# Two layer 1 groups, then four layer 2 groups in turn on TensorE: the order of a two-layer CIN kernel

## The chip, the cores and the metric

The kernel runs on one core of a Trainium2 chip. The metric is the device time of one execution in microseconds, and lower is better. Engines: TensorE (PE) multiplies matrices, VectorE (DVE), ScalarE (ACT) and GpSimd (POOL) do element-wise work, SyncE (SP) issues most DMAs.

## The reference

The input is x of 1024 samples, 64 fields and 32 embedding columns; a column of all samples and embeddings has N = 32,768 entries. Two layers of a compressed interaction network follow, in fp32:

```python
def _cin_layer(x0, hidden, W, b, n_fields, h_prev):
    Wr = W.reshape(W.shape[0], n_fields, h_prev)
    z = jnp.einsum('ofh,bef,beh->boe', Wr, x0, hidden) + b[:, None]
    return jax.nn.relu(z)
x0 = jnp.transpose(x, (0, 2, 1))
z1 = _cin_layer(x0, x0, W1, b1, F, F)            # 128 outputs
direct1, nxt = (z1[:, :H1, :], z1[:, H1:, :])
hidden1 = jnp.transpose(nxt, (0, 2, 1))
z2 = _cin_layer(x0, hidden1, W2, b2, F, H1)      # 64 outputs
out = jnp.concatenate([direct1, z2], axis=1)
return jnp.sum(out, axis=-1)                     # (1024, 128)
```

So each of the N entries needs all products of two of its 64 fields, weighted by W1, and then all products of a field with one of 64 hidden values, weighted by W2.

## The kernel before

**Tiling.** The N entries are cut in NCH = 32 chunks of CH = 1024 (two halves of 512, the width of a PSUM bank). Products of rows are made 128 partitions at a time: a "fine" tile holds x shifted by one of 8 small rotations (4 tiles of 128 partitions, x_fine, three chunks deep), a "coarse" tile holds x or the hidden values rotated by a multiple of 8. One coarse tile times the four fine tiles gives four product tiles, a *group*. Layer 1 needs L1G = 4 groups for a chunk (numbered q = 0 to 127, NQ = 128) and the squares of the fields; it uses the symmetry of x times x, so the two halves of W1 are added first (stage, sum_weights). Layer 2 needs L2G = 8 groups for a chunk (g = 0 to 255, NG = 256).

**A layer 1 group.** ScalarE copies the coarse tile into PSUM (copy1, coarse_ps, two buffers). VectorE multiplies it with four fine tiles in one instruction (group1, pairs1, two buffers, 4096 columns). ScalarE rounds each of the four tiles to the short format fp32r (round_high, high1, HIGHS = 4 tiles), and GpSimd subtracts to get what is left (rest, low1). For q < EARLY = 5 the fourth rest is made on VectorE (early_rest). TensorE then does three fp32r matmuls for each tile and half, 24 a group: high by w1_hi, high by w1_lo and low by w1_hi, into z1 (group1, L374). The last of the chunk's 16 tiles ends it. ScalarE reads z1 (read_direct for the summed outputs, read_hidden for h_base, which layer 2 uses), and VectorE sums over the embedding (reduce1).

**A layer 2 group.** The hidden tile for g comes from h_base by a rotating DMA into h_coarse (three buffers, HC = 3, rotate_hidden on SyncE, two DMAs each); ScalarE copies it into PSUM (copy2), VectorE multiplies (group2, pairs2, PAIRS2 = 3 buffers). In odd groups, and in all behind the last layer 1 group, GpSimd makes the fourth product tile (help2, L259), and VectorE's instruction has 3072 columns (L313). TensorE does 8 fp32 matmuls of 64 output rows a group, two column tiles of the array side by side, and each is two records in the trace (L387, 16 records a group), into the single bank z2. read_z2 and reduce2 end a chunk.

**Order.** Each engine runs one list, written out by hand, and semaphores count. Step q holds group1(q) and the two layer 2 groups g = 2q - 10 and 2q - 9 (LAG = 10: layer 2 runs some chunks of work behind layer 1). TensorE's list is: squares (L357, when q is the first of a chunk), group1(q), the two group2. VectorE's, ScalarE's and GpSimd's lists follow the same steps. In the first four steps VectorE also adds the two halves of W1 (L276, L279) and makes w1_lo (L285), and ScalarE w1_hi. ScalarE issues the loads of W1 and W2. SyncE issues, in this order in each step, the rotations, the fine loads of a later chunk and the coarse load for q + 3. The step after which a bank or buffer is free is a wait in front of the instruction that fills it; a wait blocks all that stands behind it in that list.

**The end of the run.** Every eighth chunk, two transposes turn the sums (turn, L398, bank z_out), ScalarE copies them (copy_out), SyncE stores them. Behind the last group1 twelve layer 2 groups remain; eight are of the last chunk, whose hidden values come from that very group1. A rotated tile for g is fetched when the buffer of g - 3 is free, for the help of GpSimd as well (rotate_hidden waits for copied and helped_made).

Of the kernel before, what the change touches and what calls it, by code (L numbers as in the profile page):

```python
# [4 lines left out]
B, F, E = 1024, 64, 32  # L5
# [20 lines left out]
LAST_Q = (NG - 1 + LAG) // 2  # L26
# [3 lines left out]
HIGHS = 4  # L30
# [6 lines left out]
EARLY = LAG // 2  # L37


def first_g(q):  # L40
    return 2 * q - LAG


def groups_of(q):
    return [g for g in (first_g(q), first_g(q) + 1) if 0 <= g < NG]


def seq1(q):
    return q + min(max(first_g(q), 0), NG)


def seq2(g):
    return min((g + LAG) // 2 + 1, NQ) + g


def is_helped(g):
    return g % 2 == 1 or g > first_g(NQ - 1)
# [11 lines left out]
def cin_program(nc, xT, w1t, w2t, small, y):  # L69
# [7 lines left out]
    with ctx:  # L77
# [21 lines left out]
        relus = sb("relus", [P, 2, HALF])  # L99
        sums = sb("sums", [P, 2, NCH, NB])  # L100
# [11 lines left out]
        z2 = ctx.enter_context(nc.psum_tensor("z2", [P, HALF], fp32))  # L112
        z_out = ctx.enter_context(nc.psum_tensor("z_out", [P, 2, P], fp32))
# [4 lines left out]
        hc_ready = [sem(f"hc_ready{k}") for k in range(HC)]  # L118
        w1_loaded = [sem(f"w1_loaded{q}") for q in range(L1G)]
# [33 lines left out]
        def rests_before(q):  # L153

            return q * NA - min(q, EARLY)

        def hc_index(g):
            return (g // L2G) * (L2G - 1) + g % L2G - 1

        @block.sync  # L160
        def _(sp):
# [23 lines left out]
            def rotate_hidden(last):  # L185

                b = last % L2G
                if b == 0 or last < -3:
                    return
                g = last + (HC if b + HC < L2G else HC + 1)  # L190
                if g >= NG:
                    return
# [22 lines left out]
            load_coarse(1)  # L215
            load_coarse(2)
            for q in range(LAST_Q + 1):
                if q < 2:
                    load_fine(1, 2 * q, 2)
                elif q == 3:  # L220
                    load_fine(2, 0, 2)
                elif 3 < q < 6:
                    load_fine(2, q - 2, 1)
                rotate_hidden(first_g(q))
                rotate_hidden(first_g(q) - 1)
                if q % L1G == 1 and q >= 9:
                    load_fine(q // L1G + 1, 0, 2)
                elif q % L1G > 1 and q >= 9:
                    load_fine(q // L1G + 1, q % L1G, 1)
                load_coarse(q + XC + 1)  # L230
                if q % (L1G * GRP) == 14 and q > 14:
                    store((q - 14) // (L1G * GRP) - 1)
# [4 lines left out]
        def _(pool):  # L237
# [5 lines left out]
            def rest(q, a):  # L243
                t = q * NA + a
                if q < EARLY and a == NA - 1:
                    return
# [4 lines left out]
            def help2(g):  # L251
# [6 lines left out]
                coarse = h_base[:] if g % L2G == 0 else h_coarse[:, hc_index(g) % HC]  # L258
# [3 lines left out]
            for q in range(LAST_Q + 1):  # L262
                if q < NQ:
                    for a in range(NA):
                        rest(q, a)
                for g in groups_of(q):
                    help2(g)

        @block.vector
        def _(dve):  # L270
            def sum_weights(q):
                dve.wait_ge(w1_loaded[q], 16)
                k = 0
                if q == L1G - 1:

                    nc.vector.tensor_tensor(stage[F:P, q, 0, k], stage[F:P, q, 0, k], stage[F:P, q, 1, k],  # L276
                                            ALU.add).then_inc(w1_summed, 1)
                    k = 1
                nc.vector.tensor_tensor(stage[:, q, 0, k:NA], stage[:, q, 0, k:NA], stage[:, q, 1, k:NA],  # L279
                                        ALU.add).then_inc(w1_summed, 1)  # L280

            def split_weights(q):
                dve.wait_ge(w1_hi_made, q + 1)
                k = q * NA
                nc.vector.tensor_tensor(w1_lo[:, k:k + NA], stage[:, q, 0], w1_hi[:, k:k + NA].bitcast(fp32),  # L285
# [30 lines left out]
            def reduce1(c):  # L316
                dve.wait_ge(direct_made, c + 1)
                nc.vector.reduce_sum(sums[:, 0, c, :], relus[:, 0, :].rearrange("p (b e) -> p b e", e=E),
                                     AX_X).then_inc(reduced1, 1)

            def reduce2(c):
                dve.wait_ge(z2_read, c + 1)
                nc.vector.reduce_sum(sums[:, 1, c, :], relus[:, 1, :].rearrange("p (b e) -> p b e", e=E),
                                     AX_X).then_inc(reduced2, 1)

            def early_rest(q):
                t = q * NA + NA - 1
                dve.wait_ge(hi_made, t + 1)
                nc.vector.tensor_tensor(low1[:, q % PAIRS1, NA - 1], pairs1[:, q % PAIRS1, NA - 1],  # L329
                                        high1[:, t % HIGHS].bitcast(fp32), ALU.subtract).then_inc(early_lo_made, 1)  # L330

            for q in range(LAST_Q + 1):
                if q < L1G:
                    sum_weights(q)
# [4 lines left out]
                if 0 < q <= EARLY:  # L339
                    early_rest(q - 1)  # L340
                if q % L1G == 2 and q >= 10:
                    reduce2((q - 10) // L1G)
                for g in groups_of(q):
# [231 lines left out]
```

## Time and profile before

| | before |
|---|---|
| median of 3 runs (lowest to highest) | 1721.53 us (1719.69 to 1724.11) |
| the profiled execution, its own time | 1720.57 us |
| its span, first to last instruction | 1718.8 us |
| TensorE busy | 1671.0 us (97%) |
| VectorE busy | 1592.9 us (93%) |
| ScalarE busy | 1064.3 us (62%) |
| GpSimd busy | 1516.6 us (88%) |
| mean granted TensorE clock | 0.996 |

The time of the execution is 1.8 us longer than its span. The busy shares say which engine can be the bound; the timeline of an engine says what it waits for and how far apart its instructions start. Matmul durations overlap (one starts before the record of the last one ends), so distances between starts are read and not durations. The granted clock is 1.00 nearly everywhere; it is lower in the first 120 us, where TensorE has waits.

### The profile page before, as it was taken

The numbers are of one execution on the slowest core, as the hardware profiler recorded it, in microseconds if no ns is written. First come the engines' busy times: TensorE is split into PE (matmuls) and PEld (weight loads), VectorE is DVE, ScalarE is ACT, GpSimd is POOL, SyncE is SP. The second block draws the span as 40 slices with busy tenths as digits, with TensorE's granted clock in tenths as the row PEclk, the third lists the DMA queues.
The fourth block names the chain that finished last, engine by engine and source line by source line (L and its number), as shares of the span: only waits on it lengthen the run. The fifth ranks groups of instructions, "written<-read, shape, count | busy, mean of one in ns | idle before, by whom it ended". The sixth has DMA issues, their size and how long they took to land.

```text
span 1718.8 us, 19606 instructions
## 1 busy us (share of the span) xinstructions
PE 1671.0 (97%) x7304; PEld 863.8 (50%) x7304; DVE 1592.9 (93%) x465; ACT 1064.3 (62%) x1129; POOL 1516.6 (88%) x646
## 2 busy tenths in 40 slices
PE   4799999999999999999999999999999999999997
PEld 2455555555555554554554555555555555455552
DVE  6799999999999999999999999999999999999985
ACT  4666566666566666566666566666666666666642
POOL 5798999998998988998989988989999989999983
PEclk9899999999999999999999999999999999999999
DMA  9645676656666656766656766656766556766532
GB/s 239 145 120 140 167 170 149 148 141 143 169 164 154 147 138 145 175 158 155 144 135 147 181 153 156 143 136 150 184 148 155 138 135 163 178 149 150 124 77 62
DMA packets 77825, 256.71 MB, mean 149 GB/s; under 512 B 14497, under 2 KB 15649, under 8 KB 77601
## 3 DMA queue, kind: packets, MB, share of 16 engines
q1 hardware_dynamic: 76864, 252.24, 61.2%
q10 hardware_dynamic: 864, 3.21, 0.7%
q8 instruction: 57, 0.93, 0.2%
q14 instruction: 40, 0.32, 0.1%
HBM read 137.43 MB, written 0.52 MB: 80 GB/s over the span
## 4 chain that ended last, share of the span: by engine, by line
PE 87%; DVE 5%; issue 2%; DMA 2%; POOL 1%; ACT 1%; SPq 0%; ACTq 0%; DVEq 0%; POOLq 0%
PE z L387 48%; PE z L374 38%; DVE pairs L304 3%; PE z L357 2%; DVE pairs L313 1%; DMA x_fine<-xT 1%; POOL low L248 1%; DMA pairs<-w1t 1%; ACT high L466 0%; POOL pairs L259 0%; DVE pairs L279 0%; DVE low L329 0%; DMA h_coarse<-h_base 0%; SPq L200 0%; ACT h_base L476 0%
## 5 line engine op out<-in xcount | busy, mean ns | idle before, releaser
L248 POOL TENSOR_TENSOR low<-pairs,high 128x1024 fp32r<-128x1024 f32 x507 | 1204.1, 2398 | 170.5 <-ACT high L466 168.7
L313 DVE TENSOR_TENSOR pairs<-x_fine,coarse_ps 128x3072 f32<-128x3072 f32 (+1 forms) x256 | 988.3, 3863 | 83.4 <-PE z L387 43.3
L387 PE MATMUL z<-pairs,w 128*64 128x512 f32 x4096 | 906.7, 595 | 6.0 <-DVE pairs L313 5.2
L466 ACT ACTIVATE high<-pairs 128x1024 fp32r<-128x1024 f32 x512 | 526.8, 1048 | 344.4 <-DVE pairs L304 335.4
L304 DVE TENSOR_TENSOR pairs<-x_fine,coarse_ps 128x4096 f32<-128x4096 f32 x127 | 560.7, 4415 | 15.7 <-DMA x_fine<-xT 5.9
L387 PEld LDWEIGHTS z<-pairs,w 128*64 128x64 f32 x4096 | 282.9, 137 | 564.9 <-issue 553.8
L374 PE MATMUL z<-high,w_hi 128*128 128x512 f32 x1024 | 417.8, 408 | 20.8 <-POOL low L248 18.5
L374 PE MATMUL z<-high,w_lo 128*128 128x512 f32 x1024 | 402.4, 393 | 0.0
L374 PE MATMUL z<-low,w_hi 128*128 128x512 f32 x1024 | 400.6, 391 | 0.0
L259 POOL TENSOR_TENSOR pairs<-x_fine,h_coarse 128x1024 f32<-128x1024 f32 x132 | 318.0, 2410 | 18.4 <-ACT coarse_ps L459 15.3
L459 ACT ACTIVATE coarse_ps<-h_coarse 128x1024 f32<-128x1024 f32 x224 | 228.2, 1020 | 92.4 <-DVE pairs L313 63.7
L374 PEld LDWEIGHTS z<-high,w_hi 128*128 128x128 f32 x1024 | 193.6, 189 | 164.0 <-issue 108.4
L445 ACT ACTIVATE coarse_ps<-x_coarse 128x1024 f32<-128x1024 f32 x128 | 131.0, 1023 | 152.9 <-DVE pairs L313 146.6
L374 PEld LDWEIGHTS z<-low,w_hi 128*128 128x128 f32 x1024 | 193.7, 189 | 42.0
L374 PEld LDWEIGHTS z<-high,w_lo 128*128 128x128 f32 x1024 | 194.2, 190 | 35.0
L476 ACT ACTIVATE h_base<-z,small_sb 64x1024 f32<-64x1024 f32 x64 | 71.1, 1111 | 1.6
L434 ACT ACTIVATE squares<-x_fine 64x512 f32<-64x512 f32 x64 | 40.4, 631 | 37.4 <-DMA x_fine<-xT 36.6
L357 PE MATMUL z<-squares,small_sb 64*128 64x512 f32 x128 | 38.0, 671 | 15.6 <-ACT squares L434 11.8
L484 ACT ACTIVATE relus<-z,small_sb 64x512 f32<-64x512 f32 x64 | 43.2, 675 | 5.8 <-PE z L374 5.4
L459 ACT ACTIVATE coarse_ps<-h_base 128x1024 f32<-128x1024 f32 x32 | 32.3, 1010 | 0.0
L357 PEld LDWEIGHTS z<-squares,small_sb 64*128 64x128 f32 x128 | 10.1, 192 | 40.4 <-issue 40.4
L492 ACT ACTIVATE relus<-z,small_sb 128x512 f32<-128x512 f32 x32 | 22.1, 690 | 10.6 <-PE z L387 9.9
(19 smaller groups left out, 78.7 us busy)
## 6 DMA issues: line engine op xcount, KB each, us to landing
h_coarse<-h_base SPq DMA_DIRECT2D x448, 256.0 KB, 3.7
x_coarse<-xT SPq DMA_DIRECT2D x256, 256.0 KB, 4.8
x_fine<-xT SPq DMA_DIRECT2D x128, 256.0 KB, 4.6
x_fine<-xT SPq DMA_DIRECT2D x64, 512.0 KB, 7.0
pairs<-w1t ACTq DMA_DIRECT2D x4, 512.0 KB, 12.2
w<-w2t ACTq DMA_DIRECT2D x1, 1024.0 KB, 22.4
y<-y_sb SPq DMA_DIRECT2D x8, 64.0 KB
small_sb<-small ACTq DMA_DIRECT2D x1, 65.0 KB, 6.1
```

What stands on the lines that cost most here:

```text
L248: nc.gpsimd.tensor_tensor(low1[:, q % PAIRS1, a], pairs1[:, q % PAIRS1, a], high1[:, t % HIGHS].bitcast(fp32), ALU.subtract).then_inc(lo_m ...
L259: nc.gpsimd.tensor_tensor(pairs2[:, g % PAIRS2, NA - 1], x_fine[:, (g // L2G) % FINE, NA - 1], coarse, ALU.mult).then_inc(helped_made, 1)
L304: nc.vector.tensor_tensor(pairs1[:, q % PAIRS1], x_fine[:, c % FINE], spread(s), ALU.mult).then_inc(pairs_made, 1)
L313: nc.vector.tensor_tensor(pairs2[:, g % PAIRS2, 0:n], x_fine[:, c % FINE, 0:n], spread(s, n), ALU.mult).then_inc(pairs_made, 1)
L357: mm = nc.tensor.matmul(z1[:, h, :], diag[F * h:F * h + F, :], squares[F * h:F * h + F, :], start=True, stop=False)
L374: mm = nc.tensor.matmul(z1[:, h, :], w[:, k * NA + a, :], p[:, h * HALF:(h + 1) * HALF], start=False, stop=(k == L1G - 1 and a == NA - 1 a ...
L387: mm = nc.tensor.matmul(z2[F * h:F * h + F, :], w2[:, NA * b + a, :], pairs2[:, g % PAIRS2, a, h * HALF:(h + 1) * HALF], start=(b == 0 and ...
L445: nc.scalar.activation(coarse_ps[:, s % 2], x_coarse[:, q % XC], ACT.Copy).then_inc(copied, 1)
L459: nc.scalar.activation(coarse_ps[:, s % 2], source, ACT.Copy).then_inc(copied, 1)
L466: nc.scalar.activation(high1[:, t % HIGHS], pairs1[:, q % PAIRS1, a], ACT.Copy).then_inc(hi_made, 1)
L476: nc.scalar.activation(h_base[F * h:F * h + F, :], z1[H1:O1].rearrange("p h n -> p (h n)"), ACT.Relu, bias=b1_sb[H1:O1]).then_inc(hidden_m ...
L484: rd = nc.scalar.activation(relus[F * h:F * h + F, 0, :], z1[0:H1, h, :], ACT.Relu, bias=b1_sb[0:H1])
```

## The change

TensorE's list is now: for k = 0, 1, ... squares (k even), group1(2k) and group1(2k + 1), then four layer 2 groups g = 4k - 10 to 4k - 7 (burst2). The other lists follow: VectorE makes the two layer 1 products of k, then the last layer 2 product of burst k - 1, then the first three of burst k. SyncE, GpSimd and ScalarE have the same shape, with ScalarE's copies of coarse tiles and its roundings interleaved. Besides:

- z2 has two banks, one for odd and one for even chunks; the transposes' output z_out and the weight sums lie in the same two banks, so there are new waits (y_copied before a chunk's first layer 2 group, reduced1 and reduced2 before the reads, which share one relus buffer now).
- High tiles: six instead of four.
- The two halves of W1 are added by TensorE, as two matmuls by the identity for each q of the first four, into w1_sum; ScalarE rounds from there and VectorE takes the difference. The loads of W1 and W2 are issued later, between ScalarE's other work.
- In the first five q one or two rests (instead of one) are made on VectorE; the first three roundings start as soon as their own product is there.
- The seven rotated tiles of the last chunk go into pairs1, which is free by then, all in a row (rotate_last), and no longer through h_coarse.

The core of the diff:

```diff
-HIGHS = 4
+HIGHS = 6
...
-EARLY = LAG // 2
...
+EARLY = 5
+
+
+def pool_rests(q):
+
+    return NA if q >= EARLY else NA - 1 - q % 2
+
+
+def burst2(k):
+
+    return [g for g in range(4 * k - LAG, 4 * k - LAG + 4) if 0 <= g < NG]
+
+
+def part2(k, j):
+
+    return [g for g in burst2(k) if (g + LAG) % 4 == j]
...
-        z2 = ctx.enter_context(nc.psum_tensor("z2", [P, HALF], fp32))
-        z_out = ctx.enter_context(nc.psum_tensor("z_out", [P, 2, P], fp32))
+        z2 = ctx.enter_context(nc.psum_tensor("z2", [P, 2, HALF], fp32))
+
+        w1_sum = [z2[:, k].rearrange("p (a o) -> p a o", a=NA) for k in range(2)]
+
+        z_out = z2[:, (GRP - 1) % 2, 0:2 * P].rearrange("p (k o) -> p k o", k=2)
...
+            def rotate_last():
+
+                sp.wait_ge(hidden_made, 2 * NCH)
+                for g in range(LAST_G + 1, NG):
+                    b = g % L2G
+                    for u in range(2):
+                        sp.dma_start(rotated(g)[F * u:F * u + F],
+                                     h_base[8 * b:8 * b + F, :]).then_inc(last_ready[b - 1], 16)
...
+            for k in range(LAST_K + 2):
+                for a in range(NA + 1):
+                    if a == 2:
+                        for g in part2(k - 1, 3):
+                            help2(g)
+                    if a < NA and 2 * k < NQ:
+                        rest(2 * k, a)
+                for a in range(NA + 1):
+                    if a == 4:
+                        for j in range(3):
+                            for g in part2(k, j):
+                                help2(g)
+                    if a < NA and 2 * k < NQ:
+                        rest(2 * k + 1, a)
...
+            for k in range(LAST_K + 2):
+                step1(2 * k)
+                step1(2 * k + 1)
+                for g in part2(k - 1, 3):
                     group2(g)
-                if q % L1G == 0 and 0 < q <= NQ:
-                    reduce1(q // L1G - 1)
-            reduce2(NCH - 1)
+                for j in range(3):
+                    for g in part2(k, j):
+                        group2(g)
+                if k % 2 == 0 and 2 <= k <= 2 * NCH:
+                    reduce1(k // 2 - 1)
+                if k % 2 == 1 and k >= 5:
+                    reduce2((k - 5) // 2)
...
+            def sum_weights(q):
+
+                pe.wait_ge(w1_loaded[q], 16)
+                if q >= 2:
+                    pe.wait_ge(w1_lo_made, q - 1)
+                out = w1_sum[q % 2]
+                nc.tensor.matmul(out, ident[:], stage[:, q, 0], start=True, stop=False)
...
-                if b == 0 and c > 0:
-                    pe.wait_ge(z2_read, c)
+                if b == 0 and c > 1:
+
+                    pe.wait_ge(z2_read, c - 1)
+                    if c > GRP:
+                        pe.wait_ge(y_copied, (c - 1) // GRP)
...
+            for k in range(LAST_K + 1):
+                if 2 * k < NQ:
+                    if k % 2 == 0:
+                        squares1(k // 2)
+                    for q in range(2 * k, 2 * k + 2):
+                        if q + 1 < L1G:
+                            sum_weights(q + 1)
+                        group1(q)
+                if k % (2 * GRP) == 3 and k > 3:
+                    turn(k // (2 * GRP) - 1)
+                if k == 2:
                     pe.wait_ge(w2_loaded, 16)
-                    pe.wait_ge(ident_made, 1)
-                for g in groups_of(q):
+                for g in burst2(k):
                     group2(g)
...
+            for k in range(2, LAST_K + 2):
+                u, v = 2 * k, 2 * k + 1
+                if k % (2 * GRP) == 5 and k > 5:
+                    copy_out(k // (2 * GRP) - 1)
+                if u < NQ:
+                    round_high(u, 0)
+                for g in part2(k - 1, 3):
+                    copy2(g)
+                if u < NQ:
+                    round_high(u, 1)
+                if u < NQ:
+                    round_high(u, 2)
+                if u < NQ:
+                    round_high(u, 3)
+                for g in part2(k, 0):
+                    copy2(g)
+                if k % 2 == 0 and u <= NQ:
+                    read_direct(k // 2 - 1)
+                if k % 2 == 0 and u <= NQ:
+                    read_hidden(k // 2 - 1)
+                if k % 2 == 1 and k >= 5:
+                    read_z2((k - 5) // 2)
+                if k % 2 == 0 and u < NQ:
+                    square(k // 2)
+                if u < NQ:
+                    round_high(v, 0)
+                for g in part2(k, 1):
+                    copy2(g)
+                if u < NQ:
+                    round_high(v, 1)
+                for g in part2(k, 2):
+                    copy2(g)
+                if u < NQ:
+                    round_high(v, 2)
+                copy1(u + 2)
+                if u < NQ:
+                    round_high(v, 3)
+                copy1(v + 2)
```

## Rows read from the trace of the kernel before

**Rows 1.** The page, part 1: busy time, share of the span, instructions

```profile
PE 1671.0 (97%) x7304; PEld 863.8 (50%) x7304; DVE 1592.9 (93%) x465; ACT 1064.3 (62%) x1129; POOL 1516.6 (88%) x646
```

**Rows 2.** Stretch table: us, PE, PEld, DVE, ACT, POOL busy, clock, DMA share, GB/s

```profile
84.12:1664.96 1580.84, 1579.99 (x6959) 819.01 (x6958) 1501.81 (x426) 1006.45 (x1066) 1443.04 (x612) 1.00 0.62 150
```

**Rows 3.** TensorE's timeline, one step: start, us, engine, line, operation, count

```profile
816.28 0.50 PE L374 MATMUL z<-high,w_hi 128*128 128x512 f32 x1
...
816.85 0.39 PE L374 MATMUL z<-low,w_hi 128*128 128x512 f32 x1
...
821.62 0.39 PE L374 MATMUL z<-low,w_hi 128*128 128x512 f32 x1
821.94 7.09 PE L387 MATMUL z<-pairs,w 128*64 128x512 f32 x32
828.96 0.50 PE L374 MATMUL z<-high,w_hi 128*128 128x512 f32 x1
```

**Rows 4.** TensorE's timeline, the squares at a chunk's beginning

```profile
841.64 1.13 PE L357 MATMUL z<-squares,small_sb 64*128 64x512 f32 x4
```

**Rows 5.** TensorE's timeline, behind the last layer 1 block; idle before in brackets

```profile
1664.96 13.95 PE L387 MATMUL z<-pairs,w 128*64 128x512 f32 x64
1679.71 13.95 PE L387 MATMUL z<-pairs,w 128*64 128x512 f32 x64 [0.79 <-ACT relus L492]
1695.28 7.09 PE L387 MATMUL z<-pairs,w 128*64 128x512 f32 x32 [1.62 <-DVE pairs L313]
1705.99 7.09 PE L387 MATMUL z<-pairs,w 128*64 128x512 f32 x32 [3.63 <-DVE pairs L313]
```

**Rows 6.** VectorE's timeline: two 4096-column products in a row, two of 3072

```profile
816.30 4.41 DVE L304 TENSOR_TENSOR pairs<-x_fine,coarse_ps 128x4096 f32<-128x4096 f32 x1
820.63 4.42 DVE L313 TENSOR_TENSOR pairs<-x_fine,coarse_ps 128x4096 f32<-128x4096 f32 x1
...
1681.65 6.61 DVE L313 TENSOR_TENSOR pairs<-x_fine,coarse_ps 128x3072 f32<-128x3072 f32 x2
```

**Rows 7.** Groups by line and form: count, busy us, mean ns, idle before

```profile
L476 ACT ACTIVATE h_base<-z,small_sb 64x1024 f32<-64x1024 f32 x64 | 71.1, 1111 | 1.6
L484 ACT ACTIVATE relus<-z,small_sb 64x512 f32<-64x512 f32 x64 | 43.2, 675 | 5.8 <-PE z L374 5.4
L434 ACT ACTIVATE squares<-x_fine 64x512 f32<-64x512 f32 x64 | 40.4, 631 | 37.4 <-DMA x_fine<-xT 36.6
L318 DVE TENSOR_REDUCE sums<-relus 128x16 f32<-128x512 f32 x32 | 21.7, 679 | 3.2 <-ACT relus L484 3.2
```

**Rows 8.** GpSimd's timeline: four rests in a row

```profile
1652.58 9.42 POOL L248 TENSOR_TENSOR low<-pairs,high 128x1024 fp32r<-128x1024 f32 x4
```

**Rows 9.** The rotated tiles (h_coarse): their DMAs' landing times

```profile
DMA to landing us min/median/max: 2.9/3.7/7.0
```

**Rows 10.** VectorE's timeline in the start: weight sums, alone and beside GpSimd

```profile
5.46 0.69 DVE L279 TENSOR_TENSOR pairs<-pairs 128x512 f32<-128x512 f32 x1 [5.46 <-DMA pairs<-w1t]
...
27.57 1.21 DVE L329 TENSOR_TENSOR low<-pairs,high 128x1024 fp32r<-128x1024 f32 x1
28.71 2.88 DVE L279 TENSOR_TENSOR pairs<-pairs 128x512 f32<-128x512 f32 x1
...
37.91 2.37 DVE L276 TENSOR_TENSOR pairs<-pairs 64x128 f32<-64x128 f32 x1
```

**Rows 11.** TensorE's timeline in the start: the first blocks and their waits

```profile
22.09 0.77 PE L374 MATMUL z<-high,w_hi 128*128 128x512 f32 x1 [8.20 <-POOL low L248]
...
49.06 0.79 PE L374 MATMUL z<-high,w_hi 128*128 128x512 f32 x1 [2.16 <-DVE low L329]
...
63.17 2.08 PE L357 MATMUL z<-squares,small_sb 64*128 64x512 f32 x4 [3.79 <-issue]
```

**Rows 12.** Stretch table (columns: rows 2) behind a wait; DMA, first 40 us

```profile
49.10:52.20 3.10, 3.10 (x7) 2.43 (x8) 0.08 (x1) 2.22 (x4) 3.10 (x2) 0.50 0.24 45
...
DMA packets 2732, 9.57 MB, mean 239 GB/s; under 512 B 412, under 2 KB 540, under 8 KB 2604
```

More of the change, by code:

```diff
@@ L118, in cin_program @@
         hc_ready = [sem(f"hc_ready{k}") for k in range(HC)]
+        last_ready = [sem(f"last_ready{b}") for b in range(1, L2G)]
         w1_loaded = [sem(f"w1_loaded{q}") for q in range(L1G)]
@@ L151, in fine_count, with early_before, rotated, rotated_ready @@
             return 96 * (c // FINE) + (0, 64, 96)[c % FINE]
-        def rests_before(q):
-            return q * NA - min(q, EARLY)
+        def early_before(q):
+            return sum(NA - pool_rests(k) for k in range(min(q, EARLY)))
         def hc_index(g):
             return (g // L2G) * (L2G - 1) + g % L2G - 1
+        def rotated(g):
+            if g < LAST_G:
+                return h_coarse[:, hc_index(g) % HC]
+            return pairs1[:, (g % L2G - 1) // NA, (g % L2G - 1) % NA]
+        def rotated_ready(engine, g):
+            if g < LAST_G:
+                engine.wait_ge(hc_ready[hc_index(g) % HC], 32 * (hc_index(g) // HC + 1))
+            else:
+                engine.wait_ge(last_ready[g % L2G - 1], 32)
         @block.sync
@@ L214, in _ @@
                                  x_rows(xT, 2 * a + u, 0)).then_inc(first_fine[a], 16)
[L215 to L232, printed above, removed]
+            for q in range(1, 4):
+                load_coarse(q)
+            load_fine(1, 0, 2)
+            for k in range(LAST_K + 2):
+                for g in part2(k - 1, 3):
+                    rotate_hidden(g)
+                if k == 2:
+                    for g in range(-HC, 0):
+                        rotate_hidden(g)
+                if k % 2 == 1 and k > 1:
+                    load_fine((k + 1) // 2, 2, 1)
+                for g in part2(k, 0):
+                    rotate_hidden(g)
+                if k % 2 == 1 and k > 1:
+                    load_fine((k + 1) // 2, 3, 1)
+                for j in range(1, 3):
+                    for g in part2(k, j):
+                        rotate_hidden(g)
+                if 2 * k == NQ:
+                    rotate_last()
+                load_coarse(2 * k + 4)
+                if k == 0:
+                    load_fine(1, 2, 2)
+                elif k % 2 == 0:
+                    load_fine(k // 2 + 1, 0, 2)
+                load_coarse(2 * k + 5)
+                if k % (2 * GRP) == 5 and k > 5:
+                    store(k // (2 * GRP) - 1)
             store(NCH // GRP - 1)
@@ L339, in _ @@
                 if 0 < q <= EARLY:
[L340 to L343, printed above, removed]
[L344 to L347 removed]
+                    early_rests(q - 1)
+            for k in range(LAST_K + 2):
+                step1(2 * k)
+                step1(2 * k + 1)
+                for g in part2(k - 1, 3):
+                    group2(g)
+                for j in range(3):
+                    for g in part2(k, j):
+                        group2(g)
[3 more added lines that the diff above has]
+                    reduce2((k - 5) // 2)
         @block.tensor
@@ L537, in _ @@
-            read_z2(NCH - 1)
+            act.wait_ge(small_loaded, 16)
+            for a in range(NA):
+                round_high(0, a)
+                if a == 1:
+                    load_w1(1)
+            copy1(1)
+            round_w1(0)
+            load_w1(2)
+            for q in range(1, L1G):
+                round_w1(q)
+                round_high(q, 0)
+                round_high(q, 1)
+                copy1(q + 1)
+                round_high(q, 2)
+                round_high(q, 3)
+                if q == 1:
+                    load_w1(3)
+                if q == 2:
+                    act.dma_start(w2[:], w2t).then_inc(w2_loaded, 16)
```

167 lines of the change are left out of this document (70 added, 97 removed).

## The prediction

> **What bounds the kernel now.** I read the page's busy shares first [rows 1]. TensorE is busy 97% of the span, VectorE 93%, GpSimd 88%: three engines stand close together, so a saving on TensorE counts only as far as the other two can follow. The stretch table [rows 2] then gives the middle: from 84.12 us (the first layer 2 matmul) to 1664.96 us (the first layer 2 matmul behind the last layer 1 block) TensorE is busy 1579.99 of 1580.84 us, so it alone sets the pace there. Ahead of it and behind it stand stalls [rows 5, 11]. So the change is to be priced in three parts: start, middle, end.
>
> What busy TensorE does with its time is in its timeline [rows 3]. One step, from 816.28 to 828.96, is 12.68 us: 24 layer 1 matmuls, then 32 records for two layer 2 groups. Within layer 1, starts lie 0.227 us apart (from 816.85 to 821.62 are 21 intervals, 4.77 us); 24 of them are 5.45 us. For layer 2 the four-group burst at the end [rows 5] has one block of 64 records lasting 13.95 us where 32 last 7.09 us, so two groups more cost 6.86 us, 3.43 us a group. 5.45 + 6.86 = 12.31 us, and the step takes 12.68: **0.37 us** is neither kind of work. It sits at the changes of kind: 0.32 us from the last layer 1 start to the first layer 2 start where 0.227 is usual, 0.57 us over the first two intervals of layer 1 where 0.45 is, and the rest about the first layer 2 records. The chunk's squares add 1.06 us (a block of 1.13, whose last 0.07 overlap what follows, [rows 4]).
>
> The page "TensorEngine Tiling (Array Packing)" of the Trainium skill, section Key Properties, says that a change of tiling mode drains TensorE. Layer 1 uses the whole array and layer 2 two column tiles, and the 0.37 us fits that; by that rule the cost goes with the number of changes.
>
> **The change, part by part.** *Alternations.* Layer 1 blocks that are followed by layer 2 were 123 (q = 5 to 127); with two q to a burst they are 62 (k = 2 to 63), so the middle loses 61 x 0.37 = 22.6 us. No matmul goes. Bounds: nothing (the 0.37 belongs to every group and not to the change), and 22.6. I take 22.6, of which 0.4 falls in the start below and 22.2 in the middle; the 64-record block at full pace is the nearest row.
>
> *Can VectorE follow?* TensorE wants a burst every 2 x 12.68 - 0.37 = 25.0 us, and 1.06 more each second time, mean 25.53. VectorE has for it two layer 1 products, four layer 2 products (two of 4096, two of 3072 columns) and one reduction. A 4096 takes 4.41 us, but starts lie 4.33 apart (816.30 to 820.63), a 3072 needs 3.26 (two in 6.61, less 0.08 of overlap), a reduction 0.68 less such an overlap, 0.6 [rows 6, 7]: 4 x 4.33 + 2 x 3.26 + 0.6 = 24.45 us. There is a loop: the product for the second q of the next burst may start only when TensorE has finished that buffer, at the end of its layer 1 block (about 0.25 us later by the handover), and 24.45 us of work lie behind it before the same wait comes again. It fits in 25.0 with 0.3 to 0.5 us left. With plain durations (25.0) it would just not, so this is thin. I set TensorE's end of layer 1 at 0. VectorE: second product to 4.6, fourth group of the running burst to 7.9 (TensorE needs it at 10.3), then groups for the next burst to 12.2, 15.5, 19.8, the reduction, and the first product to 24.7. TensorE reaches the next layer 2 burst at 25.0, with three groups ready: no starving.
>
> *Can GpSimd follow?* Eight rests and two helps at 2.36 us (four in 9.42, [rows 8]) are 23.6 us of 25.0. It starts on a burst's tiles at 0.9 after the first product ends, 25.9 on my clock, does the fourth group's help in third place, and ends the eighth rest at 47.4. With four high tiles the seventh and eighth rounding would wait for TensorE's third and fourth tile; with six they wait only for its first and second, at 40.6 and 42.0. TensorE wants the eighth low tile at 39.0 + 7 x 1.36 = 48.6. Margin 1.2 us; four high tiles would eat it. After that comes the other help (49.8).
>
> *ScalarE* has slack but a strict order. In every second burst the reads of z1 (2 x 0.68 and 2 x 1.11) and the squares (2 x 0.63) stand between the copies for the first and second layer 2 group [rows 7]: 29.8 + 1.0 + 1.4 + 2.3 + 1.3, one rounding, one copy end at 37.7, where VectorE wants the copy at 37.2. A stall of 0.5 us, in the burst that is 1.06 us longer anyway, so it costs nothing; without that cover it would cost 15 us.
>
> *SyncE* issues the same DMAs in another order. The tight one: it waits for the help of the second group (49.8) before it rotates the tile whose copy ScalarE wants at 54.8. Two issues and a landing of 3.7 us (2.9 to 7.0, [rows 9]) give 54.2. Behind that wait stand the other rotation, two coarse loads and the next fine loads, which have more than 10 us.
>
> *z2 in two banks* takes ScalarE's read of z2 out of TensorE's path. The one wait on it that the end shows is 0.8 us at 1678.9 [rows 5]; elsewhere it is hidden already. The transposes move with the same cost (0.2 us each), and wait for a reduction that ends some 5 us before they are due.
>
> *The end.* After its last layer 1 block TensorE had stalls of 0.79, 1.62 and 3.63 us between four blocks [rows 5], waiting for rotated tiles that come one behind another through three buffers. Now the seven are rotated at once into free tiles: hidden values are there at 3.9 us after the last layer 1 matmul, 14 issues of 0.6 us and a landing end at 17 to 20, and the first is wanted at about 20. VectorE needs 3.26 us for a group where TensorE needs 3.43. All three stalls go: -6.0 us. The last 5.7 us (reduce, transpose, copy, store) stay.
>
> *The start.* The weight sums leave VectorE, which works without a pause there: 2.88 us for the third, 2.37 for the first piece of the fourth [rows 10], some 9 us for the last three. TensorE does them instead, eight fp32 matmuls of 512 columns, each two records; from 64 records in 13.95 us [rows 5], 0.43 for two, that is 0.9 us each at the full clock and twice that at 1.2 GHz, 1.7 to 3.4 us for a q. From 49.06 on, behind a wait of 2.16 us, the granted clock is 0.50, 1.2 GHz in place of 2.4, and 3.1 us hold 7 layer 1 matmuls where 14 would fit; the first one at 22.09 is as long [rows 11, 12]. The sum, its rounding (0.6) and split (0.7) come ahead of layer 1 of each of the first four q. Loading W1 now begins behind ScalarE's first copy, at about 7 us and not at 0.7, behind 2.6 MB of x; at the 239 GB/s of the first 40 us [rows 12] I get the first sum near 20 us and layer 1 at 24.7, 2.6 us later than the 22.1 of now. After it a q costs a product (4.4), a split (0.8), one or two rests on VectorE (1.2 to 2.4) and a last tile (1.5), 8.4 us in the mean where now it is 9.3 (from 22.1 to 59.4, where the wait of 3.79 us before 63.17 begins, for four). So the fourth ends at 55.6, not 59.4. The reads of z1 wait for four roundings ahead of them, and the squares stand behind them (now they are done before): TensorE goes on at 62.8 and not at 65.2. q = 4 and 5 run nearly without stall to 75.2 (now 84.1), then group 0. But group 1 stands behind the products of q = 6 and 7 in VectorE's queue, ready at 83.1: a new wait of 4.5 us, and 1.2 GHz again behind it, at a cost of about 1.6 us, eight matmuls by 0.2, as at 49.06 [rows 12]. Layer 1 of q = 6, 7 to 99.2, groups 2 to 5 to 113.1. The kernel of now reaches that point at 84.12 + 7.02 + 2 x 12.68 = 116.5. So -3.4 us; bounds -8 (all loads early, no cold matmul) and +7 (each of the four sums 1.7 us later).
>
> **The sum,** against the profiled execution: 113.1; then 120 layer 1 blocks of 5.45 (654.0), 250 groups of 3.43 (857.5), 60 pairs of changes of 0.37 (22.2), 30 squares (31.8), transposes 0.6, small stalls as now 1.0; end 5.7. Together 1685.9 us of span, against 1718.8. The execution's own time is 1.8 us above its span, and the median of the runs 1.0 above that execution: 1688.7, say **1689 us**, 1.9% faster.
>
> **Rivals.** *A: the 0.37 us is not the price of a change of kind,* for example a cost of each group's first weight load. For it: the first layer 2 loads also look odd. Against it: the 64-record block is uniform across four groups. Then 22.2 us stay away: 1711.
> *B: ScalarE's order becomes the bound (the slower side).* Place: every second burst, where a late rotation holds ScalarE, and the z1 reads and squares stand behind it. If that rotation lands in 7.0 us and not 3.7, the copy comes 2.7 us late; with the 0.5 of above and 1.6 us of slack (1.06 of squares, 0.5 of VectorE), 1.6 us are left each time, 30 times: +50, 1739. It decides from a loss of 1.3 us, a landing of about 6.7 us. For it: the slack of VectorE is thin, and the slowest rotation of now does land in 7.0. Against: the median landing [rows 9], and DMA engines busy only 0.62 of the middle [rows 2].
> *C: the start gives nothing back.* VectorE's early rests rise from 5 to 7, each with two inputs in SBUF. An add of 512 columns took 2.88 us beside GpSimd and 0.69 us alone, one of 64 x 128 2.37 us [rows 10]. If the six that lie on the chain each lose up to 1.7 us, +10: 1699. Against: by my working GpSimd has finished when most of them start, and the five of now took 1.2 us each.
> The page "GPSIMD Engine Reference" of the Trainium skill, in its table of specifications, names contention between VectorE and GpSimd for instructions with two SBUF inputs; the 2.88 against 0.69 us agrees.
>
> **How the numbers follow.** Forecast 0.60 (1680 to 1697), C 0.11 (1694 to 1704), A 0.12 (1700 to 1712), B 0.10 (1720 to 1745), VectorE's loop a little too long so that most is given back 0.07 (1708 to 1724). The range 1679 to 1712 leaves out B, most of the last and a little below. What a measurement can tell from no change is about 0.3%, 1716 to 1727. Faster: 0.60 + 0.11 + 0.12 + half of the last = 0.86; same 0.05; slower 0.09.
>
> **What the changed profile would show.** A layer 1 block of 48 matmuls with one gap of 0.32 us behind it and starts of four groups 25.0 us apart; TensorE without idle time from about 113 us on; no stall after the last layer 1 block; VectorE's idle time before the second layer 1 product, released by TensorE. Wrong it would be if TensorE waited for lows or products in each burst, if ScalarE waited for rotated tiles in every second one, or if layer 1 began after 28 us.

## The result: a quarter of the forecast gain, and the profile after

| | before | after |
|---|---|---|
| median of 6 runs (lowest to highest) | 1721.69 us (1719.69 to 1724.54) | 1713.28 us (1710.27 to 1714.69) |
| ratio, 95% interval | | 0.9948 (0.9938 to 0.9959) |
| span of the profiled execution | 1718.8 us | 1708.5 us |

Faster by 8 us where 32 were forecast, and just above the forecast's range. The profiled executions differ by 10.3 us of span. From the squares of chunk 2 to those of chunk 31 a chunk takes 51.80 us in the mean (114.74 to 1616.92, 29 chunks), and 51.85 us in the kernel before (116.50 to 1620.20). So the middle, where 22.2 us were forecast, gives 1.5 us in all; the start gives 1.8 us and the end 7.0 us. The page of the changed kernel has the same busy shares as [rows 1]:

```profile
PE 1662.0 (97%) x7322; PEld 871.8 (51%) x7322; DVE 1580.9 (93%) x462; ACT 1055.6 (62%) x1129; POOL 1508.9 (88%) x644
...
L543 ACT ACTIVATE coarse_ps<-h_coarse 128x1024 f32<-128x1024 f32 x217 | 220.2, 1015 | 200.3 <-DMA h_coarse<-h_base 191.4
```

The second line (costliest groups: busy us, mean ns, idle before and what ended it) says where to look: ScalarE stands 191 us waiting for rotated hidden tiles, 32 times, against 27.8 us before: once a chunk for 5.4 to 6.7 us, and 12.2 us at the end. ScalarE has slack, so the 191 us are no loss by themselves. The timelines show what they reach, in one of the slower chunks. TensorE, two bursts and the odd burst's gap (start, us, operation, count, idle before):

```profile
800.63 13.95 PE L471 MATMUL z<-pairs,w 128*64 128x512 f32 x64
814.52 0.50 PE L455 MATMUL z<-high,w_hi 128*128 128x512 f32 x1
...
825.06 0.50 PE L455 MATMUL z<-high,w_hi 128*128 128x512 f32 x1 [0.71 <-POOL low L308]
...
826.65 13.95 PE L471 MATMUL z<-pairs,w 128*64 128x512 f32 x64
840.53 1.13 PE L423 MATMUL z<-squares,small_sb 64*128 64x512 f32 x4
841.59 0.50 PE L455 MATMUL z<-high,w_hi 128*128 128x512 f32 x1
...
852.69 13.96 PE L471 MATMUL z<-pairs,w 128*64 128x512 f32 x64
866.58 0.50 PE L455 MATMUL z<-high,w_hi 128*128 128x512 f32 x1
```

The undisturbed burst is as forecast: 841.59 to 866.58 is 24.99 us. The one before, 814.52 to 840.53, takes 26.01: TensorE waits 0.71 us for the low tile with index 7, the last of the eight, and loses 0.3 us more at the restart. Both with the squares: 52.06 us a chunk where 51.06 were forecast and [rows 3, 4] give 4 x 12.68 + 1.06 = 51.8 for the kernel before. TensorE has such a wait 18 times in 30 chunks, of 0.2 to 0.7 us; in the mean a chunk loses 0.7 us. VectorE, ScalarE and SyncE in the same stretch:

```profile
806.06 10.94 DVE L370 TENSOR_TENSOR pairs<-x_fine,coarse_ps 128x3072 f32<-128x3072 f32 x3
819.22 4.42 DVE L370 TENSOR_TENSOR pairs<-x_fine,coarse_ps 128x4096 f32<-128x4096 f32 x1 [2.21 <-ACT coarse_ps L543]
...
818.16 1.03 ACT L543 ACTIVATE coarse_ps<-h_coarse 128x1024 f32<-128x1024 f32 x1 [6.65 <-DMA h_coarse<-h_base]
...
801.31 1.11 SPq L241 DMA_DIRECT2D h_coarse<-h_base  x2
802.46 1.73 SPq L223 DMA_DIRECT2D x_coarse<-xT  x2
804.29 1.28 SPq L215 DMA_DIRECT2D x_fine<-xT  x2
805.62 1.24 SPq L223 DMA_DIRECT2D x_coarse<-xT  x2
810.14 1.12 SPq L241 DMA_DIRECT2D h_coarse<-h_base  x2
811.30 1.24 SPq L215 DMA_DIRECT2D x_fine<-xT  x2
```

In the odd burst VectorE stands still for 2.21 us in front of the third group's product. Its copy waits for a tile whose rotation SyncE issued at 810.14 and which lands at 818.1: 8 us, where the median of before was 3.7 [rows 9]. The stretch table (us; PE, PEld, DVE, ACT, POOL busy; clock; DMA share; GB/s) has the reason:

```profile
788.00:802.00 14.00, 14.00 (x64) 9.75 (x62) 13.22 (x6) 7.32 (x9) 13.22 (x6) 1.00 0.26 59
802.00:806.00 4.00, 4.00 (x22) 1.41 (x20) 4.00 (x1) 4.00 (x5) 3.02 (x2) 1.00 0.90 224
806.00:810.00 4.00, 4.00 (x21) 1.29 (x18) 4.00 (x3) 3.74 (x5) 4.00 (x2) 1.00 1.03 232
810.00:814.00 4.00, 4.00 (x22) 1.29 (x18) 4.00 (x2) 1.50 (x2) 4.00 (x3) 1.00 1.05 230
814.00:818.00 4.00, 4.00 (x19) 2.91 (x16) 3.00 (x1) 0.00 (x0) 4.00 (x3) 1.00 1.01 230
...
822.00:828.00 6.00, 5.29 (x25) 3.07 (x25) 6.00 (x3) 1.09 (x2) 5.36 (x3) 1.00 0.08 18
```

From 802 to 822 us the DMA engines are full at some 230 GB/s, just before and behind it nearly idle; the mean over the middle is 0.64, and it was 0.62 in [rows 2]. From the wait for GpSimd's last help of the even burst (801.2) on, SyncE issues a rotation, coarse, fine and coarse tiles, 2.6 MB up to 806.9; then, behind a wait for GpSimd's next help, the late rotation at 810.1 and 2.1 MB in all up to 815.9. The chain of work that ended last goes through that DMA:

```profile
807.72 2.35 POOL pairs L319
...
810.66 7.47 DMA h_coarse<-h_base
...
819.12 1.05 ACT high L553
...
820.24 1.88 POOL low L308
...
825.06 1.65 PE z L455 x6
```

ScalarE's list is strict: behind the late copy stand the roundings for the last two tiles of layer 1, GpSimd makes their low parts from 820.24 on, and TensorE wants them.

### The profile page after: what moved, and what is told of

Read it like the earlier page. It is cut to its first block, busy times and chain, and to the rows that moved or that the text cites. A ratio compares the mean times of both kernels' runs of the same rounds, so it can differ in the third digit from the quotient of the medians.

```text
span 1708.5 us, 19702 instructions
## 1 busy us (share of the span) xinstructions
PE 1662.0 (97%) x7322; PEld 871.8 (51%) x7322; DVE 1580.9 (93%) x462; ACT 1055.6 (62%) x1129; POOL 1508.9 (88%) x644
## 4 chain that ended last, share of the span: by engine, by line
PE 25%; DVE 18%; issue 15%; ACT 14%; DMA 12%; POOL 11%; SPq 4%; ACTq 0%; DVEq 0%
PE z L471 14%; DVE pairs L361 13%; PE z L455 10%; POOL low L308 8%; ACT high L553 7%; DMA x_fine<-xT 6%; DMA h_coarse<-h_base 6%; DVE pairs L370 4%; ACT coarse_ps L543 4%; POOL pairs L319 4%; SPq L241 2%; ACT squares L519 2%; SPq L215 1%; DVE sums L377 1%; ACT h_base L564 1%
## 5 line engine op out<-in xcount | busy, mean ns | idle before, releaser
L370 DVE TENSOR_TENSOR pairs<-x_fine,coarse_ps 128x3072 f32<-128x3072 f32 (+1 forms) x256 | 977.8, 3862 | 83.5 <-ACT coarse_ps L543 75.7
L471 PE MATMUL z<-pairs,w 128*64 128x512 f32 x4096 | 894.4, 594 | 4.3 <-DVE pairs L370 4.3
L471 PEld LDWEIGHTS z<-pairs,w 128*64 128x64 f32 x4096 | 288.8, 137 | 576.8 <-issue 560.2
L361 DVE TENSOR_TENSOR pairs<-x_fine,coarse_ps 128x4096 f32<-128x4096 f32 x127 | 555.8, 4414 | 17.5 <-PE z L455 10.8
L543 ACT ACTIVATE coarse_ps<-h_coarse 128x1024 f32<-128x1024 f32 x217 | 220.2, 1015 | 200.3 <-DMA h_coarse<-h_base 191.4
L319 POOL TENSOR_TENSOR pairs<-x_fine,h_coarse 128x1024 f32<-128x1024 f32 x125 | 299.3, 2394 | 6.2 <-PE z L471 4.2
L384 DVE TENSOR_REDUCE sums<-relus 128x16 f32<-128x512 f32 x32 | 21.7, 679 | 6.8 <-ACT relus L584 6.8
```

The costliest lines, as they stand in the source:

```text
L319: nc.gpsimd.tensor_tensor(pairs2[:, g % PAIRS2, NA - 1], x_fine[:, (g // L2G) % FINE, NA - 1], coarse, ALU.mult).then_inc(helped_made, 1)
L361: nc.vector.tensor_tensor(pairs1[:, q % PAIRS1], x_fine[:, c % FINE], spread(s), ALU.mult).then_inc(pairs_made, 1)
L370: nc.vector.tensor_tensor(pairs2[:, g % PAIRS2, 0:n], x_fine[:, c % FINE, 0:n], spread(s, n), ALU.mult).then_inc(pairs_made, 1)
L471: mm = nc.tensor.matmul(z2[F * h:F * h + F, c % 2], w2[:, NA * b + a, :], pairs2[:, g % PAIRS2, a, h * HALF:(h + 1) * HALF], start=(b == 0 ...
L543: nc.scalar.activation(coarse_ps[:, s % 2], source, ACT.Copy).then_inc(copied, 1)
```

## The experiments

Theory Q: the changed kernel issues its loads in a heap, so one rotated tile a chunk is late, and that alone takes 22 us. Rival V: VectorE's and GpSimd's lists, 24.5 us of work for 25.0, are the bound, and the late tile only fills a pause.

**Four edits of the changed kernel.** The first moves two loads:

```diff
-                if k % 2 == 1 and k > 1:
-                    load_fine((k + 1) // 2, 2, 1)
                 for g in part2(k, 0):
                     rotate_hidden(g)
                 if k % 2 == 1 and k > 1:
+                    load_fine((k + 1) // 2, 2, 1)
                     load_fine((k + 1) // 2, 3, 1)
```

> The changed kernel with one change in SyncE's list: in odd bursts the two 0.5 MB loads of fine tiles are issued behind the first two rotations, where one of them now stands between them. Theory Q (the rotated tile for the third group of odd bursts lands 8 us after its issue because the DMA engines are full with 4 MB of loads issued in 14 us; VectorE stands still for 2.2 us behind it, once a chunk): the tile lands 1 to 2 us sooner, the time falls by 8 to 20 us, to about 1700. Rival V (VectorE's and GpSimd's own work with its handovers, 24.5 to 25.5 us a burst, is the bound, and the late tile only fills a pause that would be there anyway): within 3 us of 1713. The load for the next chunk comes later, which could cost a few us by either.

Measured: 1711.94 us, ratio to before 0.9948 (0.9933 to 0.9962). The rotation was issued at 811.98 and its copy began at 820.20, 8.2 us later: nothing gained. This forecast of theory Q missed. The edit leaves the bytes ahead of the rotation as they were, and puts half a megabyte of rotation behind it where half a megabyte of fine tile stood; so it says only that the order behind the late rotation is of no account.

The second leaves out the loads of fine tiles from the fourth chunk on (the counts that wait for them are adapted, and the output is another one):

```diff
-                if c >= NCH:
+                if c >= FINE:
                     return
```

> The changed kernel without the loads of fine tiles from the fourth chunk on (layer 1 and 2 of chunks 3 to 31 use the x of the first three, so the output is another one): 60 MB less on the DMA engines, every instruction of the four compute engines as before. Theory Q: rotated tiles land in about 4 us everywhere, ScalarE's wait for them (191 us in the changed kernel) all but goes, TensorE has a burst each 25.0 us and the time is 1687 to 1694, near the forecast of 1689. Rival V: 1708 to 1714.

Measured: 1688.9 us, ratio 0.9814 (0.9799 to 0.9828). TensorE is busy 1522.00 of 1522.00 us between 118 and 1640 (1512.24 of them in the changed kernel). With every instruction of the compute engines kept, the forecast's 1689 is there. V falls.

The third brings the issue forward:

```diff
                 for a in range(NA + 1):
-                    if a == 2:
+                    if a == 1:
                         for g in part2(k - 1, 3):
                             help2(g)
```

> The changed kernel with GpSimd's help for the fourth group of the burst before made behind the first rest of a burst and not behind the second, in each burst. The rotation that waits for this help is issued 2.4 us sooner, while the loads ahead of it are the same. Theory Q, if the issue time counts in full: -2.2 us a chunk at most, of which TensorE gives back what it lacks (0.7 to 1.0 us), so about 1690 to 1695; if the engines are simply full, the tile lands as late as before and it is 1710. Rival V: 1713, or a little more, since the low tiles come 2.4 us later.

Measured: 1710.57 us, ratio 0.9936 (0.992 to 0.9953). Against the start of the layer 2 block (804.20 here, 800.63 in the changed kernel) the rotation was issued at +7.2 us and not at +9.5, and its copy began at +17.9 and not at +17.5. Asked for 2.3 us sooner, it came no sooner, as the expectation had it for full engines (1710). The SyncE and ScalarE rows:

```profile
811.38 1.12 SPq L241 DMA_DIRECT2D h_coarse<-h_base  x2
...
822.09 1.03 ACT L543 ACTIVATE coarse_ps<-h_coarse 128x1024 f32<-128x1024 f32 x1 [7.01 <-DMA h_coarse<-h_base]
```

What lay ahead of the rotation can be estimated. In the changed kernel 2.6 MB were issued from 801.31 on, and the DMA engines moved 211 GB/s for the 8.8 us up to 810.14, 1.9 MB: some 0.8 MB were left, and the rotation landed in 8.0 us. Here 206 GB/s for 6.5 us are 1.3 MB, so 1.3 MB were left, and it took 10.7 us. Each 0.5 MB ahead costs about what 230 GB/s make of it, 2.2 us (2.7 measured). The time of landing is set by the bytes still ahead.

The fourth moves a megabyte into the idle stretch:

```diff
-                if c >= FINE and a == 0:
-
+                if c >= FINE:
                     last = (c - FINE) * L2G + L2G - 1
-                    sp.wait_ge(pairs_made, seq2(last) + 1)
-                    sp.wait_ge(helped_made, helped(last))
-                    sp.wait_ge(squares_made, 2 * (c - FINE + 1))
+                    if a == 0:
+                        sp.wait_ge(pairs_made, seq2(last) + 1)
+                        sp.wait_ge(squares_made, 2 * (c - FINE + 1))
+                    elif a == NA - 1:
+                        sp.wait_ge(helped_made, helped(last))
...
+                if k % 2 == 0 and k > 0:
+                    load_fine(k // 2 + 1, 0, 2)
                 for j in range(1, 3):
                     for g in part2(k, j):
                         rotate_hidden(g)
...
-                elif k % 2 == 0:
-                    load_fine(k // 2 + 1, 0, 2)
```

> The changed kernel with the first 1 MB of a chunk's fine tiles issued some 9 us sooner: behind VectorE's last product that reads the old tiles, where it waited for GpSimd's last help too (which reads only the fourth tile; the wait for that help now stands ahead of the fourth tile's load). The DMA engines are idle in that stretch. Theory Q: the rotation for the third group of odd bursts lands in 4 to 6 us and not 8, the pause of VectorE goes, time 1688 to 1696. Rival V: 1710 to 1715.

Measured: 1688.93 us, ratio 0.9814 (0.9799 to 0.9828), the same as without the loads. Its stretch table, and TensorE's timeline from one burst ahead of the squares to the same burst of the next chunk:

```profile
118.00:1640.00 1522.00, 1522.00 (x6806) 812.49 (x6806) 1458.27 (x416) 974.97 (x1039) 1401.80 (x595) 1.00 0.64 153
```

```profile
815.97 13.96 PE L472 MATMUL z<-pairs,w 128*64 128x512 f32 x64
829.85 1.13 PE L424 MATMUL z<-squares,small_sb 64*128 64x512 f32 x4
842.02 13.95 PE L472 MATMUL z<-pairs,w 128*64 128x512 f32 x64
867.00 13.53 PE L472 MATMUL z<-pairs,w 128*64 128x512 f32 x62
```

815.97 to 867.00 is 51.03 us a chunk. A chunk's matmuls are those of the kernel before, in which a TensorE just as busy takes 51.78 us, 0.75 us more: that is the price of the two pairs of changes that are gone, and rival A falls too.

**Place or time, and how much.**

> The kernel of the run e4_fine_early with its place for the first 1 MB of fine tiles (ahead of the rotation for the second group of even bursts), but with the wait of the changed kernel, for GpSimd's last help. What made e4 faster is either that SyncE issues the load ahead of the others (place) or that the bytes move while the DMA engines are idle (time). If it is time, as theory Q says, this kernel is as slow as the changed one or slower, 1712 to 1725: the same megabyte now moves in the full stretch and stands even ahead of two rotations. If it is the place, 1689 to 1695.

Measured: 1719.78 us, ratio 0.9998 (0.9989 to 1.0008). Same place in the list, old wait: the whole gain of the change is lost, with ScalarE waiting 1.7 and 5.8 us for rotated tiles in one burst. The place alone does not help; it is the time at which the bytes move.

> e4_fine_early with half of the early megabyte: 0.5 MB (one fine tile) at the early place, the second 0.5 MB at the place of the changed kernel. At 230 GB/s 0.5 MB are 2.2 us, which is just the pause that VectorE has in the changed kernel. Theory Q: the pause shrinks to a few tenths and the time is 1690 to 1698. If the size ahead of the rotation does not matter and only the order of issues does, 1710 to 1715.

Measured: 1688.83 us, ratio 0.9814 (0.9801 to 0.9828). Half of the megabyte is as good as all of it, a little better than the 1690 to 1698 expected. The late tile's copy here, and one chunk later in e4:

```profile
803.34 1.03 ACT L546 ACTIVATE coarse_ps<-h_coarse 128x1024 f32<-128x1024 f32 x1 [1.65 <-DMA h_coarse<-h_base]
```

```profile
854.30 1.03 ACT L544 ACTIVATE coarse_ps<-h_coarse 128x1024 f32<-128x1024 f32 x1 [1.63 <-DVE pairs L371]
```

The copy now waits 1.65 us for the DMA, where in e4 it waits 1.63 us for VectorE: the landing is just in time. The rotation was issued at 798.54 and its copy began 4.8 us later; by the same estimate 0.3 MB were ahead of it. What is issued behind it is the same as in the changed kernel.

> The kernel before (two layer 2 groups behind each layer 1 group) with the same edit of the fine loads as in e4_fine_early: the first 1 MB issued as soon as VectorE has read the old tiles. If the crowded DMA engines are a cost only of the new order, as theory Q says (before, ScalarE waited for rotated tiles 2.9 us in all outside the end), nothing moves: 1719 to 1723. If the loads cost the kernel before time too, it falls by more than 5 us, and part of e4's gain is no completion of the change but one of its own.

Measured: 1721.03 us, ratio 0.9995 (0.9986 to 1.0004). The kernel before has nothing to gain from it; ScalarE's waits for rotated tiles are 24.6 us in this run, and 0.4 of them lie in the first 1600 us. The crowding belongs to the new order.

**What the parts of the change are worth,** each undone in the kernel e4_fine_early:

```diff
-HIGHS = 6
+HIGHS = 4
```

> e4_fine_early with four high tiles in place of six. By the working of the prediction the fifth to eighth rounding of a burst then wait for TensorE's first to fourth tile, and GpSimd has four rests behind that: 1.4 + 0.3 + 1.0 + 4 x 2.36 + 1.4 = 13.5 us for a layer 1 block of 10.9, 2.6 us in each of 60 bursts, about 1845. If GpSimd's other pauses take part of it in, 1750 to 1840. Rival: the two tiles more were not needed, 1689 to 1692.

Measured: 1872.2 us, ratio 1.088 (1.0862 to 1.0898). TensorE waits in each burst for the last three or four low tiles:

```profile
842.58 0.50 PE L456 MATMUL z<-high,w_hi 128*128 128x512 f32 x1 [0.60 <-POOL low L309]
844.93 0.50 PE L456 MATMUL z<-high,w_hi 128*128 128x512 f32 x1 [0.68 <-POOL low L309]
847.29 0.50 PE L456 MATMUL z<-high,w_hi 128*128 128x512 f32 x1 [0.68 <-POOL low L309]
848.88 13.96 PE L472 MATMUL z<-pairs,w 128*64 128x512 f32 x64
```

The starts are 2.35 us apart, GpSimd's pace. 183 us over 61 bursts are 3.0 each where I had 2.6 (1845).

The second z2 bank (`c % 2` replaced by 0, and TensorE's wait for z2_read raised by one):

> e4_fine_early with layer 2 summed in one bank only, so that TensorE waits for ScalarE's read of z2 ahead of a chunk's first layer 2 group. ScalarE reads z2 in the odd burst's list, which it works off while TensorE is in the burst before: about 0.6 us ahead of the need by my clock. So 1689 to 1692 if the second bank is worth nothing but the 0.8 us of the end; if the read comes late instead, up to 2 us a chunk and 1700 to 1750.

Measured: 1722.14 us, ratio 1.0008 (0.9999 to 1.0018): 33 us slower than e4. The time that I expected (1689 to 1692) missed; the other one named there, a read that comes late, held. Its TensorE and ScalarE rows:

```profile
804.45 7.09 PE L471 MATMUL z<-pairs,w 128*64 128x512 f32 x32
812.32 7.09 PE L471 MATMUL z<-pairs,w 128*64 128x512 f32 x32 [0.79 <-ACT relus L584]
...
811.58 0.69 ACT L584 ACTIVATE relus<-z,small_sb 128x512 f32<-128x512 f32 x1 [1.41 <-PE z L471]
```

ScalarE is there in time, but the read can't begin before the chunk's last group is done, and the next chunk's first group stands right behind it in the same burst of four. So TensorE stands still for the read, 1.0 us a chunk with the restart (52.06 for 51.03). In steps of two a layer 1 block lay between the two groups and hid it. Without the second bank the bursts of four gain nothing.

The new end (`rotated` always h_coarse, no `rotate_last`):

> e4_fine_early with the last seven rotated tiles fetched one behind another through the three buffers, as in the kernel before. The prediction priced the new end at 6.0 us, of which 0.8 belongs to the second z2 bank: so 1689 + 5 = 1694, with two or three stalls of TensorE behind the last layer 1 block. Rival: in bursts of four the ring is read differently and costs nothing, 1689.

Measured: 1689.89 us, ratio 0.9824 (0.9809 to 0.9839), within 1 us of e4, where I expected 1694. TensorE's last block is whole with either; here it is without the new end:

```profile
1637.28 48.29 PE L465 MATMUL z<-pairs,w 128*64 128x512 f32 x224
```

The stalls of [rows 5] are gone without the new end too. Fourteen groups now stand behind the last layer 1 block, where there were twelve, six of them of an earlier chunk (four before), and the z2 wait is away; which of these did it wasn't tried.

**A small step on.** In the start TensorE waits 5.13 us for the squares of chunk 1:

```diff
+                if k == 2:
+                    square(1)
                 if u < NQ:
                     round_high(u, 0)
...
-                if k % 2 == 0 and u < NQ:
+                if k % 2 == 0 and u < NQ and k > 2:
                     square(k // 2)
```

> e4_fine_early with the squares of chunk 1 made by ScalarE ahead of its four roundings for q = 4, where ScalarE stands still for 2.2 us, and no longer behind the reads of z1. In the start TensorE waits 5.1 us for these squares at 57 to 62 us. If they are what it waits for, it goes on 1.28 us sooner: 1687.6. If another thing ends the start later (the low tiles or products of q = 5 to 7), no change from e12_fine_early, within 0.5 us.

> The kernel of e4_fine_early once more, on the chip and in the rounds of e11_square_first, to be compared with it: 1689 by either theory.

Measured: 1687.17 us (ratio 0.9801, 0.9788 to 0.9815) and 1690.06 us (0.9823, 0.9809 to 0.9836). The profiled spans are 1685.7 and 1686.8, and the wait is 3.8 us where it was 5.1. The intervals overlap, so the medians do not tell the two apart; by the spans and the wait about 1 us is gained. Its median is the lowest of all versions, 2.0% below the kernel before.

## Why the prediction was wrong

**The step that failed** is the one on SyncE: "Two issues and a landing of 3.7 us (2.9 to 7.0, [rows 9]) give 54.2. Behind that wait stand the other rotation, two coarse loads and the next fine loads, which have more than 10 us." I asked whether those loads had time, and not what they do to the rotation behind them. They fill the DMA engines for 20 us, and a rotation issued into that stretch lands after 8 us, not 3.7; in the middle 20.7 us are lost by it. With the 0.62 mean of [rows 2] I set the crowding aside, but a mean over many chunks of 52 us says nothing of 20 full ones in each. "If ScalarE waited for rotated tiles in every second one" was among the signs of being wrong, and it came. I also looked at one rotation only, that for the first group of even bursts; the late one is for the third group of odd bursts, released by the help of the fourth group (33.0 on my clock). In e4 ScalarE takes that tile 4.8 us after its issue, and waits for VectorE and not for the tile (849.53 to 854.30), so a landing above some 5 us delays it, and I never worked that out. Rival B had the right mechanism, a late rotation that holds ScalarE, at the wrong place and price: in every second burst, but not the one with the reads of z1, and at 0.7 us a chunk where it had 1.6 (1739).

Point by point:

- *Alternations, 0.37 us a pair, 22.2 in the middle*: right in price, though the changed kernel itself keeps next to none of it (51.80 us a chunk for 51.85). Undisturbed bursts take 24.99 us in the changed kernel, chunks 51.03 in e4 for 51.06 forecast.
- *VectorE and GpSimd can follow*: right (e2, e4), with the thin slack as worked out: VectorE is busy 1458.27 of 1522 us in e4, 95.8%, where 24.45 of 25.53 was forecast.
- *Six high tiles are needed*: right; four cost 183 us.
- *z2 in two banks, "elsewhere it is hidden already"*: wrong as a price of the part. It holds for the old order and not for the new one, in which the part is worth 33 us (e8). It left the sum as it was, since the change has the bank.
- *The end, -6.0 us*: right in the sum (the last 224 records run without a stall), wrong in the cause: the new fetch is worth at most 1 us (e7).
- *The start*: layer 1 of chunk 2 was forecast behind 113.1 us and its squares begin at 114.74, 1.6 us late; the kernel before has 116.5. That is close partly by luck: layer 1 began at 22.5 and not 24.7, the four first q then took 34 us and not 31, and behind the wait for the squares the clock was at 0.50 (1.2 GHz) from 62.09 to 67.0 us, a cost that the forecast set only behind group 1. TensorE's wait for group 1 was there (4.26 us for 4.5). Two early rests on VectorE took 4.54 us beside GpSimd where one alone takes 1.22, so rival C's mechanism was real at one of its places:

```profile
33.95 4.54 DVE L391 TENSOR_TENSOR low<-pairs,high 128x1024 fp32r<-128x1024 f32 x2
...
34.60 8.47 POOL L308 TENSOR_TENSOR low<-pairs,high 128x1024 fp32r<-128x1024 f32 x3 [2.80 <-ACT high L553]
```

The page "SBUF — State Buffer" of the Trainium skill, section "Who interferes with whom", says that a VectorE instruction with two SBUF inputs contends with a GpSimd instruction that reads SBUF, and that the contention is an exclusive lock. The trace agrees: two such rests take 2.35 us where GpSimd does not disturb them (the two from 52.66 us on), so 2.2 us are lost here, about one GpSimd instruction of 2.4, and GpSimd's three take 8.47 us where three alone take some 7.1.

- *The middle*: forecast 1519 us from chunk 2's squares to the last layer 2 block, measured 1539.7 (114.74 to 1654.47), and 1517.8 in e4. 20.7 of the 22.6 us by which the span was missed sit here, 1.6 in the start. The median was missed by 2.0 us more: it lies 3.0 us above the profiled execution, the fastest of the six, where 1.0 was forecast.

## What to carry to other kernels

When work is regrouped into longer bursts, its DMAs regroup too: write down what the issuing queue sends in each stretch, in bytes, and compare it with the rate in that stretch, not with the mean over the run. A transfer that frees itself earlier (here by splitting one wait into what each tile really needs) can move to the idle side of a burst for nothing; asking for the late one sooner only put more bytes ahead of it, and another order behind it did not help. And a second bank or buffer that is worth nothing in one order can carry the whole gain of another, so price parts in the new order.

## What the runs showed of the hardware

- A rotation inside SBUF (two DMAs of 256 KB) lands in 4.8 us with an estimated 0.3 MB still ahead of it on the same queue (e10), in 8.0 us with 0.8 MB (the changed kernel) and in 10.7 us with 1.3 MB (e3), at 206 to 233 GB/s. Issued 2.3 us sooner it landed no sooner.
- A change between full-array fp32r matmuls and column-tiled fp32 ones and back costs 0.37 us (51.78 to 51.03 us a chunk, two pairs fewer), though TensorE's record shows no idle time.
- A wait in the middle of a TensorE block costs more than the idle time shown: 0.79 us of idle in e8 and 0.71 in the changed kernel each came with 1.0 us on the chunk (52.06 for 51.03).
